# First three graphs: scores straight from the split halves, with unread TensorE passes in front of waits

**Trace summary.** How to read it: one execution, slowest core, us unless ns; L and a number is a source line. 1 busy time by engine, 2 the same in 40 slices (tenths; PEclk the granted TensorE clock), 3 DMA queues, 4 the chain that set the end, 5 groups by cost and what they waited for, 6 DMA issues and landing times.

```text
span 1797.7 us, 41647 instructions
## 1 busy us (share of the span) xinstructions
PE 1661.5 (92%) x11536; PEld 1470.9 (82%) x11536; DVE 1432.6 (80%) x4934; ACT 1376.3 (77%) x3664; POOL 1054.2 (59%) x1967
## 2 busy tenths in 40 slices
PE   4567999999999999999999999999999999998884
PEld 3455798888888898888888898888888898887763
DVE  3454788888888888888888888888888888887763
ACT  3545788888888888888888888888888888886652
POOL 1344566666766666666766666666666666664432
PEclk7778999999999999999999999999999999999997
DMA  6311111211111112222111112221111112100000
GB/s 184 77 47 47 37 50 51 53 53 53 45 39 39 39 47 53 53 53 53 44 39 39 41 47 53 53 53 53 42 39 41 41 47 53 47 12 7 7 7 12
DMA packets 70345, 82.98 MB, mean 46 GB/s; under 512 B 14880, under 2 KB 45216, under 8 KB 70304
## 3 DMA queue, kind: packets, MB, share of 16 engines
q1 hardware_dynamic: 69728, 81.72, 17.3%
q10 hardware_dynamic: 576, 0.79, 0.2%
HBM read 23.73 MB, written 8.39 MB: 18 GB/s over the span
## 4 chain that ended last, share of the span: by engine, by line
PE 63%; POOL 12%; DVE 11%; issue 8%; ACT 3%; SPq 1%; DMA 0%; POOLq 0%; DVEq 0%; ACTq 0%
PE bk_cm L565 9%; PE bk_as L486 8%; PE bk_cm L486 7%; PE bk_h L680 5%; PE bk_d L477 4%; POOL a_p L1326 4%; PE bk_b L477 4%; PE bk_at L546 4%; PE bk_at L470 3%; PE bk_ct L470 3%; PE bk_at L477 3%; POOL norm_rstd L1285 3%; DVE a_s L1079 3%; PE bk_b L565 2%; POOL c_res L1364 2%
## 5 line engine op out<-in xcount | busy, mean ns | idle before, releaser
L1326 POOL TENSOR_SCALAR a_p<-a_p,a_inv 128x256 f32<-128x256 f32 x512 | 280.5, 562 | 77.7 <-DVE a_inv L1093 77.7
L796 ACT ACTIVATE a_p<-a_s,a_max 128x256 f32<-128x256 f32 x512 | 253.7, 499 | 26.3 <-PE bk_at L470 14.2
L1079 DVE CUSTOM_DVE_ANT_0 a_s<-bk_as,neg 128x256 f32<-128x256 f32 x512 | 196.1, 420 | 81.0 <-PE bk_as L526 68.4
L1326 POOL TENSOR_SCALAR c_s<-c_s,c_inv 128x256 f32<-128x256 f32 x256 | 121.2, 487 | 183.4 <-DVE c_inv L1188 183.4
L768 ACT ACTIVATE a_pT<-bk_at 128x512 f32<-128x512 f32 x256 | 151.0, 590 | 64.3 <-PE bk_at L470 64.2
L1336 POOL TENSOR_SCALAR c_nf<-neg,c_f 128x256 f32<-128x256 f32 x256 | 119.7, 485 | 137.2 <-DVE c_f L1172 137.2
L470 PE MATMUL bk_at<-ident,a_p 128*128 128x128 f32 x1024 | 159.5, 279 | 16.8 <-ACT a_pT L768 14.5
L1283 POOL TENSOR_TENSOR norm_ve<-norm_mv,eps 128x2 f32<-128x2 f32 x160 | 59.7, 373 | 170.8 <-DVE norm_mv L1058 170.7
L486 PE MATMUL bk_cm<-c_pT_h,wh_h 128*128 128x256 f32 x512 | 155.8, 304 | 3.1 <-DVE c_el L1198 2.9
L526 PE MATMUL bk_as<-a_ks,a_qs 96*128 96x256 f32 x512 | 126.2, 329 | 34.2 <-issue 16.5
L680 PE MATMUL bk_h<-w_h,c_hT_h 128*128 128x258 f32 x512 | 148.1, 289 | 2.2 <-DVE c_hT_l L1203 2.2
(11 more groups left out here) (225 smaller groups left out, 5908.2 us busy)
## 6 DMA issues: line engine op xcount, KB each, us to landing
a_qs<-a_qh SPq DMA_DIRECT2D x256, 64.0 KB, 2.0
a_ks<-a_kh SPq DMA_DIRECT2D x248, 64.0 KB, 2.0
a_xT<-in_xT_dram SPq DMA_DIRECT2D x32, 256.0 KB, 3.1
a_res<-in_x_dram SPq DMA_DIRECT2D x32, 256.0 KB, 2.8
a_qs<-a_ql SPq DMA_DIRECT2D x128, 64.0 KB, 2.0
out_dram<-c_out SPq DMA_DIRECT2D x32, 256.0 KB, 2.2
a_ks<-a_kl SPq DMA_DIRECT2D x124, 64.0 KB, 2.0
a_ks<-a_kh ACTq DMA_DIRECT2D x8, 64.0 KB, 2.0
```

The costliest lines, as they stand in the source:

```text
L796: last = act.activation(a_p[:, h % 2, m, :], a_s[:, h % 2, m, :], ACT.Exp, bias=a_max[:, h % 2, m:m + 1], scale=-1.0, accum_out=a_sum[:, h ...
L1079: last = dve.tensor_tensor_reduce(a_s[:, h % 2, m, :], bk_as[:, m, :], neg[:, m, :], -SCALE, HUGE, ALU.add, ALU.min, a_max[:, h % 2, m:m + 1])
L1326: last = pool.tensor_scalar(p[:, m, :], p[:, m, :], inv[:, m:m + 1], 1.0, ALU.mult, ALU.mult)
```

**Starting point.**

| what | value |
|---|---|
| time, median of 3 runs | 1801.84 us (1800.72 to 1801.98) |
| the profiled execution: its time, its span | 1799.53 us, 1797.7 us |
| TensorE matmul busy | 1661.5 us, 92% of the span |
| VectorE, ScalarE, GpSimd busy | 1432.6, 1376.3, 1054.2 us |
| mean granted TensorE clock | 0.972 |
| granted clock, slices 1 to 5 of 40 (45 us each) | tenths 7, 7, 7, 8, 9 |
| TensorE busy, slices 1 to 7 | tenths 4, 5, 6, 7, 9, 9, 9 |
| DMA moved in slices 1 and 2 | 184 and 77 GB/s |

**Reference program.**

```python
q = split_heads(h @ Wq.T + bq)          # 8 heads of 32
k = split_heads(h @ Wk.T + bk)
v = split_heads(h @ Wv.T + bv)
scores = jnp.einsum('bhqd,bhkd->bhqk', q, k) * scale
scores = jnp.where(mask, -jnp.inf, scores)
attn = jax.nn.softmax(scores, axis=-1)
out = jnp.einsum('bhqk,bhkd->bhqd', attn, v)
...
x = _layernorm(x + out @ Wo.T + bo)
```

**Modification.** The first three graphs take their scores directly from the halves: six passes over 32 rows for each head instead of two over 96. Their stacks are not made, ScalarE issues no DMA, and SyncE's load of stream c waits for the low half of graph 0's keys instead of their stack. For the same three graphs TensorE makes passes into an unused bank (128 rows, 256 columns, result not read): eight ahead of the wait of a graph's first scores, four ahead of every other score's and every turn's wait. All later graphs are as before.

```diff
--- before.py
+++ after.py
@@ -164,6 +164,8 @@
     H3 = W3.shape[0]
     HC = H3 * DC
     LOW = 32
+    LIVELY = 3
+    DIRECT = 3
     SCALE = float(DH) ** -0.5
     SLOPE2, SLOPE3 = 0.2, 0.01
 
@@ -426,6 +428,8 @@
             def stack(dst, parts, low_set, stacked):
 
                 def step(g, _):
+                    if isinstance(g, int) and g < DIRECT:
+                        return
                     sp.wait_ge(low_set.sem, low_set.at(g))
                     for r, part in enumerate(parts):
                         for j in range(HG):
@@ -433,13 +437,12 @@
                                          part[j * DH:(j + 1) * DH, :, :].bitcast(F32)).then_inc(stacked.sem, 16)
                 return step
 
-            def stack_first(stack_keys):
+            def load_c_first(stack_keys):
 
                 def step(g, k):
-                    if not (isinstance(g, int) and g == 0):
-                        stack_keys(g, k)
-                    else:
-                        sp.wait_ge(k_stacked.sem, k_stacked.at(0))
+                    stack_keys(g, k)
+                    if isinstance(g, int) and g == 0:
+                        sp.wait_ge(kl_set.sem, kl_set.at(0))
                         sp.wait_ge(u2_set.sem, 1)
                         sp.wait_ge(w1_low_set.sem, 1)
                         sp.wait_ge(adjT_set.sem, 1)
@@ -453,7 +456,7 @@
 
             run(sp, SYNC, {
                 ("a", "q"): stack(a_qs, (a_qh, a_ql, a_qh), ql_set, q_stacked),
-                ("a", "k"): stack_first(stack(a_ks, (a_kh, a_kh, a_kl), kl_set, k_stacked)),
+                ("a", "k"): load_c_first(stack(a_ks, (a_kh, a_kh, a_kl), kl_set, k_stacked)),
                 ("a", "x"): load_next_xT, ("a", "mix"): load_next, ("d", "norm4"): store,
             }, end=G - 1)
             sp.wait_ge(stored.sem, stored.at(G - 1))
@@ -502,6 +505,12 @@
                     last = pe.matmul(bk_cm[:, 0, :], bv_wide[:, k, :], wo[:, k, :], start=(k == 0), stop=(k == DC - 1))
                 last.then_inc(setup_in.sem, 1)
 
+            def idle_passes(g, count):
+
+                if isinstance(g, int) and g < LIVELY:
+                    for _ in range(count):
+                        pe.matmul(bk_h2[1][:, 0, :], wq_h[:, 0, 0:P], wq_h[:, 0, :], start=True, stop=True)
+
             def aq(g, _):
                 pe.wait_ge(s_set.sem, s_set.at(g, -1))
                 pe.wait_ge(xT_low_set.sem, xT_low_set.at(g))
@@ -516,18 +525,32 @@
                 split_product(bk_as, (a_xT_h, a_xT_l), (wv_h, wv_l)).then_inc(v_in.sem, 1)
 
             def a_scores(g, h):
+                direct = isinstance(g, int) and g < DIRECT
+                idle_passes(g, 8 if h == 0 else 4)
                 if h == 0:
-                    pe.wait_ge(q_stacked.sem, q_stacked.at(g))
-                    pe.wait_ge(k_stacked.sem, k_stacked.at(g))
+                    if direct:
+                        pe.wait_ge(ql_set.sem, ql_set.at(g))
+                        pe.wait_ge(kl_set.sem, kl_set.at(g))
+                    else:
+                        pe.wait_ge(q_stacked.sem, q_stacked.at(g - DIRECT))
+                        pe.wait_ge(k_stacked.sem, k_stacked.at(g - DIRECT))
                     pe.wait_ge(v_set.sem, v_set.at(g))
                 else:
                     pe.wait_ge(s_set.sem, s_set.at(g, h - 1))
                 for m in range(NC):
-                    last = pe.matmul(bk_as[:, m, :], a_qs[:, h % HG, h // HG, m * P:(m + 1) * P], a_ks[:, h % HG, h // HG, :],
-                                     start=True, stop=True)
+                    if direct:
+                        head = slice(h % HG * DH, (h % HG + 1) * DH)
+                        parts = ((a_qh, a_kh), (a_ql, a_kh), (a_qh, a_kl))
+                        for n, (a, b) in enumerate(parts):
+                            last = pe.matmul(bk_as[:, m, :], a[head, h // HG, m * P:(m + 1) * P], b[head, h // HG, :],
+                                             start=(n == 0), stop=(n == len(parts) - 1))
+                    else:
+                        last = pe.matmul(bk_as[:, m, :], a_qs[:, h % HG, h // HG, m * P:(m + 1) * P], a_ks[:, h % HG, h // HG, :],
+                                         start=True, stop=True)
                 last.then_inc(s_in.sem, 1)
 
             def a_turn(g, h):
+                idle_passes(g, 4)
                 if h == 0:
                     pe.wait_ge(n0.in_ready.sem, n0.in_ready.at(g, -1))
                 elif h % HG == 0:
@@ -916,14 +939,6 @@
                             setup()
                 return step
 
-            def stack_first_keys():
-
-                act.wait_ge(kl_set.sem, kl_set.at(0))
-                for r, part in enumerate((a_kh, a_kh, a_kl)):
-                    for j in range(HG):
-                        act.dma_start(a_ks[r * DH:(r + 1) * DH, j, :, :].bitcast(F32),
-                                      part[j * DH:(j + 1) * DH, :, :].bitcast(F32)).then_inc(k_stacked.sem, 16)
-
             def norm_apply(n, g, src, dst, *free):
 
                 act.wait_ge(n.powers_ready.sem, n.powers_ready.at(g))
@@ -948,7 +963,7 @@
 
             run(act, SCALAR, {
                 ("a", "norm"): a_norm, ("b", "norm1"): b_norm1, ("b", "norm2"): b_norm2, ("d", "norm4"): d_norm4,
-                ("a", "x"): after(ax, wkv_high), ("a", "q"): aq, ("a", "k"): ak, ("a", "v"): after(av, stack_first_keys, w1_high, adjT_copy),
+                ("a", "x"): after(ax, wkv_high), ("a", "q"): aq, ("a", "k"): ak, ("a", "v"): after(av, w1_high, adjT_copy),
                 ("a", "scores"): a_scores, ("a", "turn"): a_turn, ("a", "mix"): a_mix_first,
                 ("b", "x"): after(bx, u2_copy), ("b", "z"): b_z, ("b", "scores"): b_scores, ("b", "turn"): b_turn,
                 ("b", "mix"): b_mix_,
```

**Forecast.** Past the start TensorE was taken as the busiest engine, the head as a chain of short steps whose savings reach the end. Terms: 8 - 7 - 4 + 10 = 7 us gained, near 1794.5 us, range 1786 to 1802.

**Outcome.** The kernel now needs 0.66% more time.

The change made the kernel slower: 1812.90 us, the median of 5 runs (1811.12 to 1818.62), against 1801.84 us before (median of 5 runs, 1797.56 to 1802.97). The ratio is 1.0066, with a 95% interval of 1.0054 to 1.0078. The forecast was 1794.5 us, between 1786 and 1802.

The account below looks back on a forecast made before the run.

Parts of the forecast that it names:

- The step that failed: First 130 us: idle passes keep TensorE's clock at 2.4 GHz, saving about 17 us, 10 of them on the path.
- The removed waits: Before the first three graphs' scores: waits for stacking go, 11.2 us; 8 us left after bare idle passes.
- The six passes: First three graphs' scores: four more passes for each of 24 heads, 13 us at the fast rate, 7 on the path.
- The idle passes: First three graphs: eight before first scores cost about 3 us bare; some 180 others, about 25 us, show 4.
- The rival: First three graphs: clock not lifted, score passes 14 us and bare idle 9 against 11.2 removed; about 1813 us, slower 0.09.
- the forecast's start: Head of the kernel: TensorE, busiest engine past the start, idles a third of the first 180 us.

**Why the prediction was wrong.**

**The main cause.** The direct scores run as six passes over 32 rows in place of two over 96, and while they make up nearly half of TensorE's work its clock stays at 1.2 GHz. In the changed kernel the granted clock was 0.50 from 25 to 53 us and from 73 to 100 us, in the first and second graph's scores, though TensorE was busy for 7.50 us of 7.50 in most of these windows. With nothing changed but the rows of these passes (128 instead of 32) the kernel took 1794.8 us instead of 1812.9 us, and in the second graph, where the clock fell in both, it was back after 7 us instead of 27. Without idle passes in either, 128 rows gave 1799.2 us instead of 1808.4 us, and the clock was back after 17 us in place of 31 and 34. At the slow clock a head took 2.70 us with 32 rows and with 128, so the rows act through the clock. In the first two graphs, then, nearly every added pass, score or idle, ran at the slow rate, and TensorE had few waits left to hide it in. The third graph's scores ran mostly at the fast clock, and there only 1.9 us were lost.

**The step that failed.** The forecast said that the idle passes, if they kept the clock at 2.4 GHz, would give back 10 us on the path, and took this for the likely case. In place of that the two slow stretches lasted until 53 and 100 us, where before the clock was up again by 46 and 84 us (it fell again at 53 and 91 us, for 7 us each). It looked at how busy TensorE would be, and not at what it would be busy with: the same change that added 128-row passes replaced the 96-row ones by 32-row ones. The mean granted clock was 0.974 to 0.976 in four of the five runs and 0.969 in the profiled one, against 0.966 to 0.972 in the runs of the kernel before, so it rose a little at most. What changed is the work that meets the slow clock: from 20 to 160 us both kernels spend 68.3 us at 0.50, with TensorE busy for 45 of them before and 66 after. The 10 us were also large by themselves: with the idle passes added to the kernel before, stacks kept, the slow time fell from 68 to 40 us and the time by 1.3 us, since TensorE had been waiting there anyway.

**The removed waits were sized rightly, except the first.** The forecast took off 7.0, 0.9 and 3.25 us. The second graph's scores start on v, at 72.37 us right after ScalarE's copy, as said; the third's start with no wait for a stack. The first graph's wait went over to VectorE's set-up, which it had hidden: VectorE takes the first score at 25.15 us instead of 30.82, 5.7 us earlier in place of 7.0. So about 9.8 us were removed, an estimate from these waits.

**The six passes.** The forecast put 7 us of them on the path, at the fast rate. With direct scores and no idle passes the kernel was 7.8 us slower than before, so they cost about 7.8 + 9.8 = 17.6 us. With 128 rows and no idle passes it was 2.5 us faster, so the passes cost about 9.8 - 2.5 = 7.3 us. These are estimates, good to about 2 us; by them the other 10 us are the clock that 32 rows keep down. That the 7 us come so near 7.3 is in part luck, since the passes over 128 rows ran partly at the slow clock too. The sum of what was measured is then -9.8 + 17.6 + 3.3 for the idle passes = 11.1 us slower, in place of 7 us faster.

**The idle passes.** The forecast had them cost 3 us ahead of the first scores and 4 us elsewhere, and give back 10, which is a gain of 3 us. They gained 4.4 us beside 128-row scores (1799.15 to 1794.79 us) and about 1.3 us beside the stacked ones, which its interval does not tell from nothing. Beside the 32-row scores they cost 3 to 6 us (1808.39 to 1812.90 us by the times; 7.8 to 11.1 us by the distance of each to the kernel before; 0.31% by the ratios). With only the eight ahead of a graph's first score left the kernel took 1806.9 us, so the eight did not cost 3 us; the cost lies in the groups of four, which at the slow clock fill 0.86 us each, two of them in the 4.43 us between two scores with a turn between.

**The rival.** The way to the other side that the forecast named, a clock that is not lifted, gave about 1813 us, and 1812.9 us were measured. It was given too little chance (0.09 for slower). That its total came out so near is luck, since its terms were not those measured: 14 us for the score passes and 9 us for the bare idle ones stood against about 18 us and 3 to 6 us. Its 14 us do not follow from its own words either: 96 passes at 0.24 us, all on the path, are 23 us. And the forecast's start, that TensorE idles a third of the first 180 us, is low: it was busy for 108.1 of them, so it idled for 40%.

**What stays open.** The 128-row passes also feed the array with other heads' values. Rows filled and amount of arithmetic went together here, and no run tells them apart. How the clock behaves with 64 rows was not tried. Rows are not all that decides: with only the first graph direct and no idle passes, the clock also stayed at 0.50 from 70 to 97 us in the second graph, whose scores were stacked over 96 rows. And the traces do not start alike: in the one with 128 rows and idle passes TensorE's passes were already at the fast rate at 12.3 us (0.12 us apart), well before the first score, where the changed kernel's were 0.21 us apart until 14.6 us. Each kernel was traced once.

**What to carry to other kernels.**

Before a stacked product is split into narrow passes, price them at the clock that the narrow passes will leave, not at the one beside them: here the split itself cost about 7 us and the clock about another 10. Idle passes are worth trying only where the real work beside them fills most of the rows; look for a rise of the granted clock in the stretch itself, since TensorE can be busier with nothing gained. Even a risen clock pays only where TensorE is what the others wait for: beside the stacked scores it rose and gave 1.3 us. When a wait is removed at the start of a kernel, look for the set-up that it was hiding.

**What the runs showed of the hardware.**

**Narrow passes and the clock.** TensorE, busy without a gap from 26 to 40 us of the changed kernel, nearly half of it with passes over 32 rows, stayed at 1.2 GHz until 53 us. With two passes over 96 rows per head and the same idle passes the clock fell at 25 us and was back at 36 us; with six over 128 rows it was back 7 us after its fall in the second graph, against 27 us with 32 rows. The Trainium skill (TensorE: Matmul & The Clock Gate, Part 1) has the gate set by how busy the array has been lately; the runs here agree that the clock falls after TensorE has waited (3.59 us before the fall at 25 us, 1.78 us before the one at 73 us), but being busy did not by itself raise it, and the measurement decides.

**A narrow pass is no shorter.** At the slow clock the 32-row score passes started 0.21 to 0.22 us apart, and so did the 128-row ones, as these rows of the changed kernel and of the one with 128 rows show:

```profile
26.57 0.41 PE L545 MATMUL bk_as<-a_kl,a_qh 32*128 32x256 f32 x1
26.78 0.41 PE L545 MATMUL bk_as<-a_kh,a_qh 32*128 32x256 f32 x1
```

```profile
62.33 0.41 PE L545 MATMUL bk_as<-a_kl,a_qh 128*128 128x256 f32 x1
62.55 0.41 PE L545 MATMUL bk_as<-a_kh,a_qh 128*128 128x256 f32 x1
```

The same page of the Trainium skill (Why this matters for your kernels) says that a single pass with K=32 takes as long as one with K=128; the trace agrees.

**VectorE beside GpSimd.** Without ScalarE's DMA issues, GpSimd's split of w1 moved from 29.6 us to 20.4 us, onto VectorE's set-up. There deg_bias took 1.66 us where it had taken 0.61, and row_of 2.06 where it had taken 1.10. Timeline of GpSimd and VectorE, changed kernel:

```profile
20.38 1.32 POOL L1316 TENSOR_TENSOR w_l<-c_out,w_h 128x512 fp32r<-128x512 f32 x1 [13.29 <-ACT w_h L786]
21.65 1.33 POOL L1316 TENSOR_TENSOR w_l<-x,w_h 128x512 fp32r<-128x512 f32 x1
```

```profile
20.18 1.66 DVE L1015 TENSOR_SCALAR deg_bias<-c_e,deg 128x256 f32<-128x256 f32 x2
21.76 2.06 DVE L1018 TENSOR_SCALAR row_of<-ones,ident 128x128 fp32r<-128x128 f32 x4
```

With direct scores alone the split ran from 21.8 us, and it was col_of (1.23 us instead of 0.15) and b_nf (1.41 instead of 0.85) that took longer. So about 2 us of the first graph's gain seem to have gone there. That the two engines get in each other's way is read from this coincidence; no run moved the split alone.
